# A reconstruction's accumulating transfers cut into two halves of eight rows

**Trace summary.** One profiled execution on the slowest core, in us unless ns is written; L12 is line 12 of the kernel. 1 busy time (PEld: TensorE's weight loads), 2 busy tenths in 40 slices (PEclk: granted clock), 3 DMA queues, 4 the chain that ended last, 5 costly groups with the idle time before them and its releaser, 6 DMA issues.

```text
span 3300.0 us, 33931 instructions
## 1 busy us (share of the span) xinstructions
PE 2986.8 (91%) x9424; PEld 1269.6 (38%) x9424; DVE 2677.9 (81%) x6981; ACT 1721.8 (52%) x2899; POOL 1947.0 (59%) x1869
## 2 busy tenths in 40 slices
PE   4997999999999999999999999999999988966767
PEld 1343343443434344343444444343434433332323
DVE  1257888888889898888899888888889879889972
ACT  4546464655546465565647465554646454343322
POOL 0036566666666666666656666665666666666651
PEclk9998999999999999999999999999999999987879
DMA  3433454544445553543545454444545452323424
GB/s 141 149 116 135 134 155 119 175 114 157 113 139 146 156 156 104 179 115 118 144 151 160 114 168 119 150 112 141 159 116 176 109 172 85 109 77 77 100 54 77
DMA packets 139148, 428.32 MB, mean 130 GB/s; under 512 B 56656, under 2 KB 56912, under 8 KB 121936
## 3 DMA queue, kind: packets, MB, share of 16 engines
q0 software_dynamic: 91776, 204.20, 25.7%
q1 hardware_dynamic: 47184, 221.96, 18.8%
HBM read 289.70 MB, written 136.31 MB: 129 GB/s over the span
## 4 chain that ended last, share of the span: by engine, by line
DVE 28%; POOL 25%; PE 22%; issue 12%; DMA 6%; ACT 4%; ACTq 0%; POOLq 0%; SPq 0%; DVEq 0%
POOL v L548 24%; PE gen_ps L1019 10%; DVE u L938 10%; PE conv_ps L1075 6%; DVE idx L838 6%; DMA u<-marked_rows,chosen 4%; DVE top L829 4%; DVE h L946 4%; PE conv_ps L1082 3%; PE gen_ps L1006 2%; ACT score L691 2%; POOL u L561 1%; ACT z L622 1%; DMA v<-gram_rows,cell 1%; DVE ce L740 1%
## 5 line engine op out<-in xcount | busy, mean ns | idle before, releaser
L548 POOL DMA_INDIRECT v<-gram_rows,cell x1280 | 1357.2, 1060 | 840.9 <-DVE cell L847 471.6
L1006 PE MATMUL gen_ps<-ct,dt 128*128 128x512 f32 x2048 | 917.4, 604 | 54.1 <-ACT rb L610 36.2
L1019 PE MATMUL gen_ps<-dn,z 128*128 128x512 f32 x2048 | 912.1, 600 | 39.0 <-ACT rb L610 26.6
L1075 PE MATMUL conv_ps<-xh,wc 128*128 128x512 f32 x1536 | 717.0, 617 | 94.8 <-ACT xa L644 92.5
L691 ACT ACTIVATE score<-h 128x512 f32<-128x512 f32 x640 | 378.8, 605 | 579.0 <-DVE h L946 356.4
L561 POOL DMA_INDIRECT u<-marked_rows,chosen x504 | 513.0, 1018 | 228.2 <-issue 149.3
L1006 PEld LDWEIGHTS gen_ps<-ct,dt 128*128 128x128 f32 x2048 | 388.2, 193 | 536.4 <-issue 515.0
L1019 PEld LDWEIGHTS gen_ps<-dn,z 128*128 128x128 f32 x2048 | 385.2, 192 | 518.7 <-issue 497.3
L938 DVE SCALAR_TENSOR_TENSOR u<-u,nl 128x512 f32<-128x512 f32 x748 | 515.1, 747 | 36.4 <-DMA u<-marked_rows,chosen 33.7
L829 DVE MAX8 top<-score 128x8 f32<-128x512 f32 x640 | 415.8, 690 | 82.8 <-ACT score L691 64.6
L1075 PEld LDWEIGHTS conv_ps<-xh,wc 128*128 128x128 f32 x1536 | 298.5, 197 | 478.1 <-issue 475.1
(11 more groups left out here) (110 smaller groups left out, 1748.7 us busy)
## 6 DMA issues: line engine op xcount, KB each, us to landing
xh<-x_paired SPq DMA_DIRECT2D x128, 650.0 KB, 5.1
y_rows<-xa SPq DMA_DIRECT2D x64, 1024.0 KB, 5.9
y_rows<-rb POOLq DMA_DIRECT2D x64, 1024.0 KB
xs<-x_pairs SPq DMA_DIRECT2D x120, 512.0 KB
v<-gram_rows,cell POOLq DMA_INDIRECT x1280, 2.4
u<-marked_rows,chosen POOLq DMA_INDIRECT x504, 3.7
xa<-x_pairs SPq DMA_DIRECT2D x4, 1024.0 KB, 7.8
dn<-atoms SPq DMA_DIRECT2D x1, 2048.0 KB, 11.5
```

The costliest lines, as they stand in the source:

```text
L548: pool.indirect_dma_start(v[:, g, k - 1, j, t:t + 1], None, cells, bass.IndirectOffsetOnAxis(ap=cell[:, g, k // (KMAX - 1), j, t:t + 1], a ...
L1006: last = pe.matmul(to[:], dt_[:, a, d, :], ct[:, g % CT_RING, a, :], start=(a == 0), stop=(a == NA - 1))
L1019: last = pe.matmul(to[:], z[:, t % 2, d // PATCH, d % PATCH, :], dn[:, d, :], start=(d == 0), stop=(d == ND - 1))
L1075: pe.matmul(conv_ps[:, a], wc[:, tap, a * CIN:a * CIN + P], rows[:, a + 1:a + 2 * CP:2, tap:tap + W], start=(tap == 0), stop=False)
```

**Starting point.**

| What | Before |
|---|---|
| time, median of 3 runs (lowest to highest) | 3298.23 us (3294.02 to 3302.02) |
| profiled execution's own time | 3301.75 us |
| its span | 3300.0 us |
| TensorE matmul busy | 2986.8 us (91%) |
| VectorE busy | 2677.9 us (81%) |
| ScalarE busy | 1721.8 us (52%) |
| GpSimd busy | 1947.0 us (59%) |
| chain that ended last, shares | DVE 28%, POOL 25%, PE 22%, issue 12%, DMA 6%, ACT 4% |
| issues of `v` gathers, accumulating transfers | 1280, 64 |

**Computes.**

```python
x = x + conv3x3_circular(group_norm(x), weight)          # layer 0
x = x + patch_omp(group_norm(x), dictionary)             # layer 1

def patch_omp(z, dictionary):        # patches of 4 x 4 x 64 = 1024 numbers, 512 atoms
    D = dictionary / norm(dictionary)
    X = patches(z)                   # 1024 patches an image
    G = D.T @ D + 1e-5 * I
    h_bar = h = (D.T @ X).T
    for k in range(5):               # five pursuit steps
        index = argmax(abs(h), not yet chosen)
        # grow the Cholesky factor with G[I, index], solve for the coefficients
        h = h_bar - sum_j x_j * G[I_j]
    return unpatch(D @ coefficients) # the reconstruction, added to x
```

**Modification.** Each accumulating transfer becomes two, of eight rows each. The first half is issued where the whole was; the second behind the gathers of the next pursuit step, in two plans and in one case in the next period (`0: [(3, (1, 1, 1))]`). At the end of the tail both halves are issued in the same place. Each half counts 16 on the semaphore, so the waits that free a slot of `rb` count 32 for each transfer.

```diff
 ADD_PLAN = {
-    5: [(2, (0, 0))], 6: [(2, (0, 1))], 8: [(2, (1, 0))], 9: [(2, (1, 1))],
+    0: [(3, (1, 1, 1))], 5: [(2, (0, 0, 0))], 6: [(2, (0, 0, 1)), (2, (0, 1, 0))], 7: [(2, (0, 1, 1))], 8: [(2, (1, 0, 0))],
+    9: [(2, (1, 0, 1)), (2, (1, 1, 0))],
 }
...
 TAIL_ADD_PLAN = {
-    11: [(4, (0, 0))], 17: [(4, (0, 1))], 20: [(4, (1, 0))], 22: [(4, (1, 1))], 25: [(3, (0, 0)), (3, (0, 1))],
-    27: [(3, (1, 0)), (3, (1, 1))], 30: [(2, (0, 0)), (2, (0, 1))],
-    31: [(2, (1, 0)), (2, (1, 1)), (1, (0, 0)), (1, (0, 1)), (1, (1, 0)), (1, (1, 1))],
+    0: [(5, (1, 1, 1))], 11: [(4, (0, 0, 0))], 12: [(4, (0, 0, 1))], 17: [(4, (0, 1, 0))], 18: [(4, (0, 1, 1))],
+    20: [(4, (1, 0, 0))], 21: [(4, (1, 0, 1))], 22: [(4, (1, 1, 0))], 23: [(4, (1, 1, 1))], 25: [(3, (0, 0, 0)), (3, (0, 0, 1))],
...
+    31: [(2, (1, 0, 0)), (2, (1, 0, 1)), (2, (1, 1, 0)), (2, (1, 1, 1)), (1, (0, 0, 0)), (1, (0, 0, 1)), (1, (0, 1, 0)),
+         (1, (0, 1, 1)), (1, (1, 0, 0)), (1, (1, 0, 1)), (1, (1, 1, 0)), (1, (1, 1, 1))],
 }
...
-                sp.wait_ge(recon_added[n], 16 * GROUPS * PHASES * images // RB_RING)
+                sp.wait_ge(recon_added[n], 32 * GROUPS * PHASES * images // RB_RING)
...
-            def add(img, g, ph):
-
-                pool.wait_ge(recon_out, at(img, GROUPS * ND, g * ND + (ph + 1) * PATCH))
-                pool.wait_ge(x1_out[g * PHASES + ph], at(img, 16, 16))
-                pool.dma_start(out[img][g, ph], rb[:, (g * PHASES + ph) % RB_RING], accum_op=ALU.add)\
+            def add(img, g, ph, half):
+
+                if half == 0:
+                    pool.wait_ge(recon_out, at(img, GROUPS * ND, g * ND + (ph + 1) * PATCH))
+                    pool.wait_ge(x1_out[g * PHASES + ph], at(img, 16, 16))
+                rows = slice(half * HR // 2, (half + 1) * HR // 2)
+                pool.dma_start(out[img][g, ph][:, rows], rb[:, (g * PHASES + ph) % RB_RING, rows], accum_op=ALU.add)\
                     .then_inc(recon_added[(g * PHASES + ph) % RB_RING], 16)
...
                     for b, what in plan.get(n, ()):
-                        add(i - b, *what)
+                        if i >= b:
+                            add(i - b, *what)
...
-                        act.wait_ge(recon_added[m % RB_RING], at(img, 16 * GROUPS * PHASES // RB_RING, 16 * (m // RB_RING)))
+                        act.wait_ge(recon_added[m % RB_RING], at(img, 32 * GROUPS * PHASES // RB_RING, 32 * (m // RB_RING)))
```

**Predicted.** It saw a loop through VectorE, GpSimd and the gathers, with GpSimd slack and TensorE nearly full. Leak of 0 to 7 us, about 1 us at the end and 0 to 4 us gain summed to +2 us: 3300 us (3286 to 3316).

**After the run.** Change in run time: +2.9%.

The kernel after takes 3393.78 us (median of 9 runs, 3387.52 to 3414.54) against 3298.12 us (10 runs of the kernel before on the same chips). The ratio is 1.0291, with a 95% interval from 1.0271 to 1.0310: it is slower, and 78 us above what was forecast as the top of the range.

The account below looks back on a forecast made before the run.

Parts of the forecast that it names:

- the ring buffer `rb` comes free one step later, before its next use: At the refill of `rb`: its slot is released one pursuit step later but still before its next use; no cost given.
- The extra issues on GpSimd: On GpSimd: four more issues per image, about 1.3 us each with the gap, 5.3 us per image, mostly off the path.
- the three starts for which the prediction counted on slack: GpSimd's starts that waited 4.95, 4.38 and 10.86 us for VectorE, in front of which the extra issues were to fit.
- 0 to 7 us of leak: Gathers right behind 1608.44 start 1.3 us later; 0 to 0.5 us per image of that leaks, 0 to 7 us in all.
- 1 us at the end: At the kernel's end: two issues replace the last one, costing about 1 us.
- count of 14 images: GpSimd's extra issues over 14 images: 74 us if all of it lay on the path.
- The gain from shorter blocks on the queue: On the DMA queue: gathers land later behind a whole transfer; halves could give back 0 to 4 us.
- TensorE is close to full: Mid-kernel: TensorE waited only 61.3 us for the eviction before its convolution, against GpSimd's 316.4 us for VectorE's cell.

**Why the prediction was wrong.**

The prediction was 3300 us (3286 to 3316), no change; measured were 3393.78 us against 3298.12, a ratio of 1.0291.

**The step that failed** is one sentence: that the ring buffer `rb` comes free one step later, before its next use. It was put down without a row and at no cost. The two-slot buffer is refilled by ScalarE's evictions. In the kernel before, the first group's first transfer was issued at 1580.07 us and its slot refilled at 1608.67 us, 28.6 us later. The place where the change issues the second half is that of the next accumulating issue, at 1607.12 us: 1.55 us ahead of the refill.

```profile
1580.07 0.98 POOL L569 DMA_DIRECT2D y_rows<-rb  x1 [5.71 <-ACT rb L610]
...
1608.67 1.11 ACT L610 ACTIVATE rb<-gen_ps 128x512 f32<-128x512 f32 x1
```

Both times stood in the trace before. A transfer frees its slot when it has landed. The three times that the kernel before waits for one, all in the tail, come about 8 to 9 us behind the issue, for the whole megabyte; so a wait of several microseconds was to be expected. The half in question took 7.08 us in the kernel after, which against 1.55 us makes about 5.5 us; 5.50 us is what ScalarE waits.

**The main cause** of the 92 us is this late release: with the late half in place but taking its bytes from another tile, so that it holds no slot (and half of the reconstruction is left out of the result), the kernel took 3297.46 us, ratio 1.0014 [0.9998, 1.0030] to the kernel before. With both halves in the old place it took 3297.72 us, and with the whole transfer delayed and no split at all 3404.15 us, against 3293.83 us for the kernel before on that chip. So the split and the new places of the traffic cost some 4 us together, 11 us at most by the intervals, and the delay costs the loss by itself.

**How the wait became time.** A steady period is the pipeline's turn of one image between head and tail; there are twelve. Twice in each of them ScalarE stands at the eviction into `rb` (5.50 and 3.61 us in one period). The bank of PSUM that it was to empty stays full, so TensorE has nothing to write to: 4.45 us in that period. In a kernel where TensorE is busy 91% of the span such a wait was not made up: a steady period takes 195.5 us where it took 189.9. Around it the granted clock falls from 1.00 to 0.50, in eleven of the twelve steady periods, and comes back some microseconds later, so that the same matmuls take longer: TensorE's busy time over the run rose from 2986.8 to 3020.0 us. The loss is thus about one third slower matmuls (33.2 us) and two thirds idle TensorE (58.9 us). The Trainium skill, "TensorE: Matmul & The Clock Gate", section "Why this matters for your kernels", says that too long an idle gap of TensorE between bursts of matmuls puts it back to the lower clock; by that rule, the trace agrees for the gap of 4.45 us. With only the first group's second slot late the gaps are 1.42 to 2.71 us, and there four of twelve were followed by 0.50 (one of 2.31 us among them) and eight left the clock at 1.00 (one of 2.71 us among them).

**Where it arises.** The profiled executions divide the loss. The steady period is measured from the first group's first transfer to the same place one period later, as a mean of eleven; the rest goes from that place in the last steady period to the end and holds that period and the tail.

| Kernel | Steady period, us | Rest, us |
|---|---|---|
| before | 189.9 | 770.6 |
| after | 195.5 | 801.1 |
| split, both halves in the old place | 190.1 | 773.4 |
| only the first group's first slot late, in the steady periods | 195.7 | 774.7 |
| only the first group's second slot late, in the steady periods | 192.1 | 769.3 |
| second group's halves late, there and in the tail | 190.0 | 784.8 |

The first slot alone makes the steady loss. Its kernel took 3370.01 us, ratio 1.0240 against 1.0017 for the split without delay, and its period is 5.7 us longer than that of the split: 3.7 us more of idle TensorE and 2.0 us of slower matmuls. The second slot alone costs 2.0 us a period (3329.19 us, ratio 1.0116), but with both late the period is no longer than with the first alone, so behind the first wait the second adds nothing. The second group's late halves cost nothing in a steady period, as its slots are refilled only in the next one, and some 11 us in the rest, against the split without delay.

Most of the remainder is the tail's. By the start of the last steady period's transfers the kernel after is 61.6 us behind (2591.01 against 2529.40 us), and the other 30.5 us arise in that period and the tail. In the tail ScalarE waits five times for a slot, 65.4 us in all (before three times, 30.5 us). The kernel with only the first slot late has the same wait in its last steady period but no delay in the tail, and its rest is 26 us shorter. So about 26 us of the 92 come from the tail's delayed transfers, two of which the change's plan moves by a step with both of their halves; this is one profiled execution against another. How they divide among the five waits stays open.

**What was right.** The extra issues on GpSimd do fit its slack: in the kernel after it still waits 7.40, 3.34 and 9.84 us for VectorE at the three starts for which the prediction counted on slack, and with the split alone the whole cost was 1.0017, about 5 us (forecast: 0 to 7 us of leak and 1 us at the end). Its count of 14 images was not right, as 64 more issues are those of 16 images, about 84 us of GpSimd and not 74; nothing hung on it. The gain from shorter blocks on the queue, forecast as 0 to 4 us, shows in no run: with the halves spread over two steps and no slot held, the ratio is 1.0014, about the same as with both halves together. The intervals, 5 us either way, are too wide to rule it out.

**What was looked at and not used.** The prediction asked of each engine whether the new work fits its idle time, and did so for the engine that issues. It did not ask it for the engine that waits for the transfer to land. That TensorE is close to full was written down as a reason why nothing would change; it was the reason why a wait of ScalarE was not absorbed.

**What to carry to other kernels.**

Before a transfer that frees a buffer is moved, read the time from its new issue to the buffer's next fill, and set it against the time to landing; here 1.55 us stood against 7.08. Delaying a part of a transfer delays the whole slot, since the slot is free only when the last part has landed. Waiting for the halves one by one would not help this kernel, as it stands: every eviction writes into all 16 rows of the slot; no run tried another layout. Where TensorE is nearly full, price a new wait of it at its length plus the slower matmuls behind it, when the clock falls: here waits of 4.07 us on average lengthened the period by 5.7 us, and waits of 2.4 us on average, with few falls of the clock, by 2.0 us.

**What the runs showed of the hardware.**

- TensorE's stops in front of the reconstruction's matmuls, twelve steady periods in each of four kernels: all 33 stops of 3.27 us or more (3.27 to 6.53) had a granted clock of 0.50 around or behind them. Of the 15 shorter ones (1.42 to 2.71 us), four had it, of 2.31 to 2.53 us, and eleven did not, the longest of 2.71 us. So the length of a stop did not decide alone.
- The kernel before has such a stop as well, at another place: TensorE waited 4.57 us in front of the convolution's matmuls at 766.91 us, and the clock was at 0.50 behind it. Over the steady periods the mean granted clock is 0.99 before and 0.97 after.
- Cutting a transfer of 1024 KB into two of 512 KB raised the packets of the software queue from 91776 to 100992 and changed the time by 1.0017 [1.0002, 1.0032]. A half landed after a median of 7.3 us (5.3 to 13.3); a whole transfer, in the kernel that delays it unsplit, after 9.4 us (7.8 to 12.3). So half the bytes did not land in half the time. The Trainium skill, "DMA: Bandwidth & Descriptors", section "Anatomy of one DMA — SWDGE (gpsimd) path", says that the semaphore is raised only once the last byte is confirmed in the target memory; the traces agree in so far as the slot comes free with the landing and not with the issue (7.08 us later at 1639.43 us), but no run here separates that receipt from the queue in front of it.
